# Samples 30 and 31 of a conditioned residual kernel computed with their weights applied to x first

### Which function is being tuned?

```python
# x: 32 samples of 32 x 512; mask: 32 x 512 x 512 int32 (0 or 1); W: 512 x 512; weights: 16 x 32 x 32
def first(x, W, b, coeff, mask):
    output = jnp.einsum('bsi,oi->bso', x, W) + b
    sign = (2 * mask - 1).astype(x.dtype)
    return output + jnp.einsum('bsi,bio->bso', x, sign) * coeff[:, None, None]

def second(x, weights, condition):
    return jnp.einsum('bct,bcd->bdt', x, weights[condition])

x = x + first(x, W, b, coeff, mask)
x = x + second(x, weights, cond)
```

### Which lines change?

Samples 30 and 31 leave the common path. While group 3 is worked on, their x is turned back to rows on TensorE (`turn_back`) and multiplied by the sample's weights (`weigh`), which gives `zT`. From then on the result of each is one sum of products of `zT` with W and with the signs (`direct`); each product has 128 columns, and the four strips of a bank hold the four quarters of the columns instead of partial sums. The bias goes into the banks by products (`spread_bias`). Samples 28 and 29 keep the second stage, with the bias put into `mix[1]` ahead of it. The last group's copies go to ScalarE and VectorE, VectorE converts the whole of piece 2, and the stores of samples 30 and 31 are taken from `y_z` in quarters.

```diff
@@ -38,6 +41,7 @@
     HALF = D // 2
+    QUARTER = D // 4
     PIECES = [(2, 0, 2 * D), (2, 2 * D, 4 * D),
@@ -45,6 +49,8 @@
     out_v = out.rearrange("(g b) s d -> g (b s) d", b=BG)
+    quarters_v = out.rearrange("b s (q e) -> b q s e", q=4)
     mask_v = mask.rearrange("b (p t) o -> b p (t o)", p=P)
@@ -81,6 +87,9 @@
         bias_all = sb("bias_all", [P, D])
+        xn = sb("xn", [C, 2, T, P])
+        zT = sb("zT", [P, 2, T, C])
+        y_z = sb("y_z", [P, 2, QUARTER])
         twice_c = sb("twice_c", [P, B])
@@ -126,6 +135,12 @@
         last_stored = sem("last_stored")
+        xn_done = sem("xn_done")
+        xn_ready = sem("xn_ready")
+        z_done = sem("z_done")
+        z_ready = sem("z_ready")
+        direct_done = sem("direct_done")
+        y_act = sem("y_act")
         block = ctx.enter_context(nc.Block())
@@ -152,11 +167,14 @@
                 store(g)
+            sp.wait_ge(y_act, 1)
+            sp.dma_start(out_v[LAST, 0:2 * S, :], y[0:2 * S, LAST, :]).then_inc(last_stored, 16)
+            sp.wait_ge(y_act, 2)
+            sp.dma_start(quarters_v[B - 2, :, :, :], y_z[:, 0, :]).then_inc(last_stored, 16)
             sp.wait_ge(y_ready, LAST + 1)
-            sp.dma_start(out_v[LAST, 0:P - S, :], y[0:P - S, LAST, :]).then_inc(last_stored, 16)
-            sp.wait_ge(y_ready, LAST + 2)
-            sp.dma_start(out_v[LAST, P - S:P, 0:HALF], y[P - S:P, LAST, 0:HALF]).then_inc(last_stored, 16)
-            sp.wait_ge(last_stored, 48)
+            sp.dma_start(quarters_v[B - 1, 2:4, :, :], y_z[2 * S:P, 1, :]).then_inc(last_stored, 16)
+            sp.wait_ge(last_stored, 64)
             sp.wait_ge(stored, 16 * LAST)
@@ -216,19 +234,31 @@
             copy_x(1, 2)
-            for b in range(3, B - 3):
+            for b in range(3, 3 * BG + 1):
+                evacuate(b)
+            for n in range(2):
+                act.wait_ge(xn_done, n + 1)
+                nc.scalar.activation(xn[:, n, :, :].rearrange("c t i -> c (t i)"), gat[n][0:C, :], ACT.Copy)\
+                    .then_inc(xn_ready, 1)
+                evacuate(3 * BG + 1 + n)
+            for n in range(2):
+                act.wait_ge(z_done, n + 1)
+                nc.scalar.activation(zT[:, n, :, :].rearrange("p t d -> p (t d)"), gat[n][:, 0:T * C], ACT.Copy)\
+                    .then_inc(z_ready, 1)
+                evacuate(3 * BG + 3 + n)
+            for b in range(4 * BG + 1, B - 3):
                 evacuate(b)
             convert_piece(0, 0, 2 * D)
             evacuate(B - 3)
-            convert_piece(2, 0, D)
+            act.wait_ge(mix_done, G)
+            nc.scalar.activation(y[0:2 * S, LAST, :], mix[1][0:2 * S, :], ACT.Copy).then_inc(y_act, 1)
             convert_piece(4, 3 * D, 3 * D + HALF)
-            evacuate(B - 2)
-            act.wait_ge(acc_done, B)
-            nc.scalar.activation(x1[:, SLOTS - 1, 0:HALF], acc[3][:, 0:HALF], ACT.Copy).then_inc(x1_ready, 1)
-            act.wait_ge(acc_done, B + 1)
-            nc.scalar.activation(x1[:, SLOTS - 1, HALF:D], gat[0][:, 0:HALF], ACT.Copy).then_inc(x1_ready, 1)
-            act.wait_ge(y_ready, LAST + 3)
-            act.dma_start(out_v[LAST, P - S:P, HALF:D], y[P - S:P, LAST, HALF:D]).then_inc(last_stored, 16)
+            act.wait_ge(direct_done, 1)
+            nc.scalar.activation(y_z[:, 0, :], gat[0][:, 0:QUARTER], ACT.Copy).then_inc(y_act, 1)
+            act.wait_ge(direct_done, 2)
+            nc.scalar.activation(y_z[0:2 * S, 1, :], gat[1][0:2 * S, 0:QUARTER], ACT.Copy).then_inc(y_act, 1)
+            act.wait_ge(y_act, 3)
+            act.dma_start(quarters_v[B - 1, 0:2, :, :], y_z[0:2 * S, 1, :]).then_inc(last_stored, 16)
         @block.vector
@@ -310,7 +340,7 @@
             dve.wait_ge(bias_ready, 1)
-            for g in range(LAST):
+            for g in range(LAST - 1):
                 dve.wait_ge(mix_done, g + 1)
@@ -319,16 +349,14 @@
                     convert(B - 3)
+                    dve.wait_ge(mix_done, LAST)
+                    finish(LAST - 1, mix[0][:, :], 0, P, 0, D)
                     convert_piece(1, 2 * D, 4 * D)
-                    convert_piece(2, D, 2 * D)
+                    convert_piece(2, 0, 2 * D)
                     convert_piece(3, 2 * D, 3 * D)
                     convert_piece(5, 3 * D + HALF, 4 * D)
-            dve.wait_ge(mix_done, G)
-            finish(LAST, mix[1][0:P - S, :], 0, P - S, 0, D)
-            dve.wait_ge(mix_done, G + 1)
-            finish(LAST, acc[0][P - S:P, 0:HALF], P - S, P, 0, HALF)
-            dve.wait_ge(mix_done, G + 2)
-            finish(LAST, acc[1][P - S:P, 0:HALF], P - S, P, HALF, D)
+            dve.wait_ge(direct_done, 3)
+            nc.vector.tensor_copy(y_z[2 * S:P, 1, :], gat[1][2 * S:P, 0:QUARTER]).then_inc(y_ready, 1)
         @block.tensor
@@ -400,6 +428,33 @@
                                         x1[:, (BG * g + j) % SLOTS, lo:lo + w], start=True, stop=True)
+            def turn_back(n):
+                for t in range(T):
+                    k = S * (B - 2 + n)
+                    last = nc.tensor.transpose(gat[n][0:C, P * t:P * t + P], xT[:, t, k:k + S], ident[:, :])
+                last.then_inc(xn_done, 1)
+            def weigh(n):
+                pe.wait_ge(xn_ready, n + 1)
+                for t in range(T):
+                    last = nc.tensor.matmul(gat[n][:, C * t:C * t + C], xn[:, n, t, :],
+                                            w2r[0:C, LAST, C * (2 + n):C * (2 + n) + C], start=True, stop=True)
+                last.then_inc(z_done, 1)
+            def direct(n, t, values, quarters, start, stop):
+                for q in quarters:
+                    last = nc.tensor.matmul(gat[n][S * q:S * q + S, 0:QUARTER], zT[:, n, t, :],
+                                            values[:, D * t + QUARTER * q:D * t + QUARTER * q + QUARTER],
+                                            start=start, stop=stop)
+                return last
+            def spread_bias(bank, b, q, lo, w):
+                j = b % BG
+                nc.tensor.matmul(bank[S * q:S * q + S, 0:w], w2r[0:C, LAST, C * j:C * j + C],
+                                 bias_all[0:C, lo:lo + w], start=True, stop=False)
             def second_stage(g):
@@ -456,40 +511,53 @@
                 second_stage(g - 1)
+                if g == LAST:
+                    direct(1, T - 1, wT, range(4), False, False)
+                    pe.wait_ge(y_ready, LAST - 1)
+                    for j in range(2):
+                        spread_bias(mix[1], B - BG + j, j, 0, D)
                 for j in range(1, BG if g < LAST else 2):
                     sample(g, j)
-            halves = [(acc[3], 0), (gat[0], HALF)]
-            pe.wait_ge(x1_ready, B - BG)
-            linear(LAST, 2, acc[2], 0, D)
-            for bank, lo in halves:
-                linear(LAST, 3, bank, lo, HALF)
+                    if g == 3:
+                        if j == 1:
+                            pe.wait_ge(colsum_ready, 1)
+                            turn_back(0)
+                            turn_back(1)
+                        else:
+                            weigh(j - 2)
+                    elif g == LAST - 2 and j == 1:
+                        pe.wait_ge(z_ready, 2)
+                        for n in range(2):
+                            for q in range(4):
+                                spread_bias(gat[n], B - 2 + n, q, QUARTER * q, QUARTER)
+                    elif g == LAST - 2:
+                        direct(0, j - 2, wT, range(4), False, False)
+                        direct(0, j, wT, range(4), False, False)
+                    elif g == LAST - 1:
+                        direct(1, j - 1, wT, range(4), False, False)
             pe.wait_ge(signs_act, 1)
             for t in range(2):
-                signed(LAST, 2, acc[2], t, 0, D)
+                direct(0, t, sgn[:, SLOTS - 2, :], range(4), False, False)
+            pe.wait_ge(x1_ready, B - 2)
+            for j in range(2):
+                last = nc.tensor.matmul(mix[1][S * j:S * j + S, :], w2r[:, LAST, C * j:C * j + C],
+                                        x1[:, BG + j, :], start=False, stop=True)
+            last.then_inc(mix_done, 1)
             pe.wait_ge(signs, B - 1)
-            for t in range(2, T):
-                last = signed(LAST, 2, acc[2], t, 0, D)
-            last.then_inc(acc_done, 1)
+            direct(0, 2, sgn[:, SLOTS - 2, :], range(4), False, False)
+            direct(0, 3, sgn[:, SLOTS - 2, :], range(4), False, True).then_inc(direct_done, 1)
+            pe.wait_ge(signs, B)
+            for t in range(2):
+                direct(1, t, sgn[:, SLOTS - 1, :], range(4), False, False)
+            pe.wait_ge(signs, B + 1)
+            direct(1, 2, sgn[:, SLOTS - 1, :], range(4), False, False)
             pe.wait_ge(signs_act, 2)
-            pe.wait_ge(signs, B + 1)
-            for bank, lo in halves:
-                for t in range(3):
-                    signed(LAST, 3, bank, t, lo, HALF)
```

(13 more changed lines are left out.)

### What does the profiler show before the change?

The page is one execution under the profiler, slowest core; times in us unless marked ns, Lnnn a source line. Parts: engine busy times, 40 slices in busy tenths (PEclk is TensorE's granted clock), DMA queues, the critical chain, the costliest instruction groups (busy, mean ns, idle before and its releaser), DMA issues.

```text
span 98.4 us, 1603 instructions
## 1 busy us (share of the span) xinstructions
PE 85.7 (87%) x678; PEld 33.1 (34%) x678; DVE 55.3 (56%) x61; ACT 27.2 (28%) x44; POOL 4.0 (4%) x8
## 2 busy tenths in 40 slices
PE   0069996999999999999999999999977987799960
PEld 0068993221228225532233223323211221123410
DVE  2022228915605991299996755575558555853860
ACT  1402222220026234022242242234222222227720
POOL 3000000000660000000000000000000000000000
PEclk9999999985579999999999999999999999999999
DMA  2999999999999999999999999999999999999974
GB/s 40 390 377 400 416 426 426 420 420 423 426 413 420 423 426 420 416 423 416 423 420 420 420 416 420 423 426 426 410 416 420 426 423 420 400 416 383 399 286 126
DMA packets 6876, 38.96 MB, mean 396 GB/s; under 512 B 805, under 2 KB 1125, under 8 KB 2646
## 3 DMA queue, kind: packets, MB, share of 16 engines
q1 hardware_dynamic: 6784, 38.77, 96.5%
q10 hardware_dynamic: 86, 0.10, 0.3%
HBM read 36.77 MB, written 2.10 MB: 395 GB/s over the span
## 4 chain that ended last, share of the span: by engine, by line
PE 44%; DMA 40%; DVE 11%; issue 2%; DVEq 1%
DMA raw<-in_mask_Bx4096x_ik_dram 35%; PE acc L386 11%; PE acc L381 10%; DVE sgn L277 9%; DMA x<-in_L_cond_W_dram 5%; PE gat L428 4%; PE acc L345 3%; PE mix L401 3%; PE acc L342 2%; PE mix L360 2%; PE gat L451 2%; PE acc L360 2%; PE acc L343 2%; DVE y L295 2%; PE mix L418 1%
## 5 line engine op out<-in xcount | busy, mean ns | idle before, releaser
L277 DVE TENSOR_SCALAR sgn<-raw,twice_c,minus_c 128x2048 f32<-128x2048 int32 x30 | 39.4, 1342 | 14.2 <-DMA raw<-in_mask_Bx4096x_ik_dram 10.7
L386 PE MATMUL acc<-sgn,xT 128*32 128x512 f32 (+1 forms) x256 | 34.3, 603 | 2.8 <-DVE sgn L277 2.7
L381 PE MATMUL acc<-wT,xT 128*32 128x512 f32 (+1 forms) x256 | 34.4, 614 | 0.9 <-DVE xT L265 0.9
L205 ACT ACTIVATE x<-acc 128x512 f32<-128x512 f32 x31 | 18.5, 598 | 49.8 <-PE acc L386 49.8
L386 PEld LDWEIGHTS acc<-sgn,xT 128*32 128x32 f32 x256 | 7.8, 112 | 25.2 <-issue 12.6
L381 PEld LDWEIGHTS acc<-wT,xT 128*32 128x32 f32 x256 | 8.2, 113 | 20.7 <-issue 20.6
L401 PE MATMUL mix<-x,w2r 128*32 128x512 f32 x62 | 8.4, 594 | 0.0
L342 PE MATMUL acc<-ident,x 128*128 128x128 f32 x8 | 2.8, 447 | 5.8 <-DMA x<-in_L_cond_W_dram 5.8
L295 DVE SCALAR_TENSOR_TENSOR y<-bias_all,w2r,mix 128x512 f32<-128x512 f32 (+1 forms) x8 | 5.9, 742 | 1.9 <-PE mix L401 1.9
L252 DVE COPY wT<-acc 128x512 f32<-128x512 f32 x2 | 1.4, 692 | 5.5 <-PE acc L345 2.8
L342 PEld LDWEIGHTS acc<-ident,x 128*128 128x128 f32 x8 | 2.2, 328 | 5.8 <-issue 5.8
(11 more groups left out here) (46 smaller groups left out, 34.5 us busy)
## 6 DMA issues: line engine op xcount, KB each, us to landing
raw<-in_mask_Bx4096x_ik_dram SPq DMA_DIRECT2D x30, 1024.0 KB, 17.4
sgn<-in_x_dram SPq DMA_DIRECT2D x2, 1024.0 KB, 11.4
out_dram<-y SPq DMA_DIRECT2D x7, 256.0 KB, 9.0
raw<-in_mask_Bx4096x_ik_dram SPq DMA_DIRECT2D x3, 512.0 KB, 17.4
x<-in_L_cond_W_dram SPq DMA_DIRECT2D x1, 1024.0 KB, 4.9
raw<-in_mask_Bx4096x_ik_dram SPq DMA_DIRECT2D x1, 256.0 KB, 17.6
raw<-in_mask_Bx4096x_ik_dram SPq DMA_DIRECT2D x2, 128.0 KB, 17.4
out_dram<-y SPq DMA_DIRECT2D x1, 192.0 KB, 2.1
```

The source lines that it names most:

```text
L205: nc.scalar.activation(x1[:, b % SLOTS, :], acc[j][:, :], ACT.Copy).then_inc(x1_ready, 1)
L277: nc.vector.tensor_scalar(sgn[:, b % SLOTS, :], raw[:, b % SLOTS, :], twice_c[:, b:b + 1], minus_c[:, b:b + 1], ALU.mult, ALU.add).then_in ...
L381: nc.tensor.matmul(bank[S * t:S * t + S, 0:w], x_of(g, j, t), wT[:, D * t + lo:D * t + lo + w], start=True, stop=False)
L386: return nc.tensor.matmul(bank[S * t:S * t + S, 0:w], x_of(g, j, t), sgn[:, slot, D * t + lo:D * t + lo + w], start=False, stop=True)
```

### How fast was the old version?

| What | Value |
|---|---|
| time, median of 3 runs | 100.02 us (99.97 to 100.04) |
| time of the profiled execution | 100.22 us |
| its span | 98.4 us |
| mean granted TensorE clock | 0.965 |
| PE busy | 85.7 us (87%) |
| DVE busy | 55.3 us (56%) |
| ACT busy | 27.2 us (28%) |
| moved by DMA | 38.96 MB, mean 396 GB/s |
| last two stores of 32 KB, issue to landing | 1.8 us |

### What was expected?

The mask stream was taken to hold most of the span, TensorE and what follows it the end. 100.02 - 1.4 (earlier last issue) + 0.1 (queues) = 98.7 us, a little less with faster rounds: 98.6 us, range 98.0 to 99.4.

### What happened to the run time?

The kernel now needs 0.93% more time.

The changed kernel takes 101.02 us (median of 4 runs, 100.87 to 101.24) where the kernel before takes 100.03 us on the same chip: a ratio of 1.0093, 95% interval 1.0074 to 1.0113. It is slower by 1.0 us, where 1.4 us less was forecast. One run of each of two later variants stood more than 1.5% above the fastest of the same kernel and is left out of their medians.

A forecast was written before the change was run, and what follows sets the result against it.

The forecast's parts named there:

- TensorE and what follows it hold the last store of the kernel before: Tail from 87.30 us: TensorE runs without a gap; the change puts the last issue near 94.7 us, about 1.4 us earlier.
- The forecast's own sum: Tail: mix for two samples near 92.4 us, six rounds at 0.27 us, last round ending near 94.2 us.
- rounds of products of 128 columns are held by their weight loads: Six last rounds on TensorE: 0.22 us each by columns, but eight weight loads took 0.34 us, so 0.27 us taken.
- the way to the slower side that was named: Extra small products in samples 12 to 27 and a TensorE clock drop delay sample 28; near 100.6 us; slower 0.06.
- The step that failed: After the last issue: the span's end, 2.2 us behind it before, moves with the issue, less about 0.1 us.
- The term of 0.1 us for the queues: DMA queues at the end: they hold the earlier last stores back little, losing about 0.1 us of the gain.
- The hole between 95 and 96 us in the queues before: DMA queues, at 0.91 and 0.42 of capacity from 94 to 96 us: stores that come earlier fill this hole.

### Why was the prediction wrong?

Main cause: the three stores of samples 30 and 31 were written with the four quarters of the columns as the outermost dimension of the target, so they ran on four, two and two of 16 DMA engines, and two of these engines had 96 packets of 512 B in line, some 2.3 us. The queues moved only 40 to 44 GB/s from 96.8 to 98.0 us. With the rows of these stores written one behind the other, so that the target's outermost count was 128 and 64 (same packets, bytes and issues), the kernel took 99.97 us instead of 101.02 us. With the outermost count of the last two stores lowered from 32 to 2 in the kernel before, it took 101.16 us instead of 100.0 us. With a separate store of 32 rows for each quarter, the rows in the same places as in the changed kernel, each store landed 2.1 to 2.3 us after its issue, so the place of the rows is not the cause.

The forecast was 98.6 us, 2.4 us below the measured time. Taken in this order by the experiments and their traces, 1.05 us of this went with the engine count (in the two traces 0.14 us of it is an earlier last issue, which isn't explained), 0.85 us with the stores already in the queues, 0.3 us is a last issue later than forecast, and 0.2 us a longer way from the last issue to the end. Without the first of these the change gained nothing (99.97 against 100.00 us).

- **That TensorE and what follows it hold the last store of the kernel before, and that the change shortens this: right.** The last store was issued at 95.16 us instead of 96.17 us. In the changed kernel this no longer set the end. Forecast was 94.7 us. The difference lies ahead of the last product: the products of sample 29 ended at 91.4 us where 91.0 us were forecast, the mix of samples 28 and 29 at 93.16 us where 92.4 us were forecast (0.8 us was allowed for a mix that took 1.08 us from its start with small products between), and ScalarE's last conversion, behind the copy of that mix, held TensorE 0.36 us more. With that conversion moved ahead of the copy, on top of the stores on all engines, the last product came 0.3 us earlier and the time stayed (99.95 us against 99.97 us), so this miss decided nothing while the queues were full. The forecast's own sum also slipped: six rounds of 0.27 us from 92.4 us end at 94.0 us, and it had 94.2 us.
- **That rounds of products of 128 columns are held by their weight loads, 0.27 us each: wrong.** They took 0.22 us, a quarter of the 0.86 us of a round with 512 columns. It erred to the safe side.
- **That the small products added to the earlier samples could delay sample 28 (the way to the slower side that was named, with 100.6 us): not what happened.** The second stage of samples 24 to 27, behind nearly all of these products, started at 87.46 us instead of 87.30 us. The kernel became slower for another reason than the one the forecast had ready. The mean granted clock was 0.963 against 0.965.
- **The step that failed: that the span ends as long after the last issue as before, but for about 0.1 us lost to the queues.** Before it was 2.2 us; after, 3.9 us. The 2.2 us were carried over from stores of 32 rows to stores of two and four quarters, though the diff showed the other shape. With these stores on all engines it was 3.2 us, and 1.05 us of the time went with them; without the 512 KB of earlier stores of the next point it was 2.4 us. The Trainium skill, page "DMA: Bandwidth & Descriptors", section "Rules for kernel authors", asks for a dimension whose size is a multiple of 16 outermost; the measured 1.05 us and 1.2 us agree.
- **The term of 0.1 us for the queues: much too small.** It measured some 0.85 us. With the stores on all engines, the kernel still gained nothing from a last issue 1.15 us earlier, and its stores of 32 KB landed after 2.2 to 2.7 us instead of 1.8 us. Without 512 KB of earlier stores they landed after 1.9 to 2.0 us, and the kernel took 99.12 us instead of 99.97 us, while the kernel before lost only 0.1 us by the same omission (100.00 against 100.12 us). The hole between 95 and 96 us in the queues before (0.42 of capacity) was counted as room; but it was there only after the backlog had drained, and the changed kernel's stores were issued from 93.8 us on, ahead of that.
- **What is left**: 99.12 us, with all engines and without the 512 KB, against 98.6 us forecast. 0.3 us of it is the later last issue (95.04 us against 94.7 us), and 0.2 us lies between the last issue and the end of the span (2.4 us against 2.2 us). 0.13 us of the latter is the issue itself, which took 0.47 us and not 0.34 us; the rest was not separated.

### What carries over to other kernels?

When a change gives a store another shape, price its landing anew: look at the outermost count of its target, since counts of 4, 2 and 2 cost 1.05 us here though the store was issued a microsecond earlier. Cutting such a store into several with 32 rows each is no cure when one engine has to issue them: six on SyncE kept it until 97.2 us, and the kernel took 100.99 us. And an earlier finish is worth only as much as the backlog in the queues lets through: remove some queued bytes from both kernels and see which one moves.

### What did the runs show of the hardware?

- A DMA engine moved packets of 512 B at about 42 in a microsecond, 22 GB/s, when only two engines worked (43 GB/s from 97 to 98 us). All 16 together moved 420 GB/s in most of the span, 26 GB/s each, with larger packets. So the packet size cost about a fifth of an engine's rate, little beside running on two engines instead of 16.
- A store issue took 0.33 to 0.34 us on the sequencer for 32 rows of 1 KB in the kernel before, and 0.76 and 0.74 us for the same two stores with an outermost count of 2 (lines below). The stores by quarters took 0.54 to 0.65 us, and those of whole 512 B rows 0.47 to 0.55 us. But in the changed kernel a store of 64 whole rows of 2 KB took 0.54 us too, where one of 96 such rows took 0.35 us before, so what lengthens an issue there is open.

```profile
...
95.55 0.76 SPq L159 DMA_DIRECT2D out_dram<-y  x1
95.97 0.74 ACTq L232 DMA_DIRECT2D out_dram<-y  x1
```

- The chain of waits gave TensorE 87% of the span after the change and 44% before, though the second stage near 87 us started within 0.16 us of its old time. From 70 to 90 us TensorE was busy for 17.3 us before and for all 20 us after, so the waits for the mask no longer show. A chain that ends four microseconds before the span does says nothing about those four.
